# One graph attention layer and one product-key attention layer: DVE's work for a head cut into pieces, one behind each row sum

## The chip, the cores and the metric

The kernel runs on one core of a Trainium2 chip. The metric is the device time of one execution in microseconds (us), the median of several runs. Engines are PE (matrix products), ACT (activations), DVE (vector work), POOL (here: indirect gathers) and SP (plain transfers).

## The reference

For 2048 nodes of 128 features, two layers are added to x. The second is fed from the first, node tile by node tile.

```python
# layer 1, graph attention, 4 heads of 32
h = (layernorm(x) @ W).reshape(n, 4, 32)
e = leaky_relu(src[:, :, None] + dst.T[None]);  e = where(adj > 0, e, -9e15)
x = x + layernorm(softmax(e) @ h) * gamma + beta
# layer 2, product-key attention, 8 heads, on xn = layernorm(x)
q = xn @ Wq * 128 ** -0.5
sim = einsum(xn @ Wq_pk, pk_keys)               # 2 halves of 128 scores for each head
scores, idx = top_k(sim, 16)                    # of each half
final, pk = top_k(scores0 + scores1, 16)        # of their 256 sums
w = softmax(final);  index = idx0 + 128 * idx1 + 16384 * head
k = sum_j w_j * keys_table[index_j];  v = sum_j w_j * values_table[index_j]
x = x + softmax(causal(q @ k.T)) @ v @ Wo
```

## The kernel before

Rows of nodes are cut into 16 tiles of 128. Each engine runs its own program, written out by hand, and waits on semaphores. A body (one tile, `t`) has eight heads (`h`), so there are 128 heads in all; `SPANS` says which tiles share a loop (1 to 3, 9 to 11, 13 to 14; the others are single).

In a head, several jobs of different age go on side by side:

- **Rows.** POOL issues 16 indirect gathers (L356); gather k brings, for each of 128 nodes, one line of 256 numbers (key and value) into `rows[:, k]`. The ring holds just one head: gathers k to k+3 of the next head wait for `row_free`, raised by DVE behind rows 3, 7, 11 and 15, and the first one for `idx_ready`. ACT scales rows 0 and 1 into two sums (`start_sums`, L514), DVE adds rows 2 to 15 (`combine`, L1128, "the row sums"), even rows into `acc`, odd ones into `acc_odd`, and `combine_end` (L1138) adds both.
- **Choice, two heads ahead.** `choose_a` (L1149 to L1192): eight best of each half of `sim`, their places, the next eight, the 54 candidate sums (`pair`), the sixteen best of these. ACT then spreads `pos` (`choice_copies`, L466 `posx`, L467, and the exp of the weights L468). `choose_b` (L1204 to L1219): compare (L1205), multiply (L1208), sum up (L1215) and offset, which gives `idx`. ACT scales the weights (`weights`, L475) behind `idx_ready`.
- **Attention over the tiles so far.** Scores of head h-1 (PE L856, one to four groups of 512 columns, tiles 0-3, 4-7, 8-11, 12-15), row maximum (`row_max`, L1226, L1236), exp (ACT L482), transposition in groups of four blocks and copy to `pt` (L437), products (PE L867), `o_t`, projection, `add_head` (L1249). In `attend_copies` ACT puts `choice_copies` behind the first copy (one group) or the second (two groups and more); in heads with `norm_now` (0 and 4 of tiles 1 to 7, 4 of tile 0) they come ahead of all copies.
- **Graph layer, tiles 0 to 7.** Each head makes one head of the graph layer of a tile ahead: mask (`graph_start`, L1071), logits, relu (ACT L443), `graph_piece` (L1083), exp (L450), products. Two graph tiles are finished per body, in heads 0 and 4 (`graph_end_a`, `graph_end_b`, with a sqrt on ACT whose function table has to be loaded). Head 5 normalizes the next tile (`norm_stats`, `front_b`).

The order of DVE in a head before: row maximum, graph pieces 0 and 1, `add_head`, rows 2 and 3, the choice down to the second eight, row 4, two small products, row 5, `pair`, row 6, top eight, row 7, last places, graph pieces 2 and 3, in heads 3 and 7 the whole mask, rows 8 to 10, `graph_end_a`, compare, row 11, multiply, row 12, sum up, row 13, offset, rows 14 and 15, `combine_end`, first half of the next row maximum. `mark` counts `dve_step` up, and DVE waits for it where it reads what it wrote; `link` does both.

## Time and profile before

| | us |
|---|---|
| median of 3 runs | 2776.46 (2775.98 to 2788.41) |
| the profiled execution, its own time | 2783.07 |
| its span | 2781.2 |
| busy: DVE, POOL, PE, ACT | 2150.1, 2038.5, 1962.1, 1372.0 |
| L1128, row sums, 1792 of them | 859.1 |
| L356, gathers, 2048 of them | 2010.9 |

Rows of a timeline give start, duration, engine, line, operation, output and inputs, and in brackets how long the engine was idle before and who ended that. A row of waits gives who waited for whom, the sum in us, how often, and the longest.

### The profile page before, as it was taken

What the parts mean: (1) busy time and instruction counts of PE and PEld (TensorE: products, weight loads), DVE (VectorE), ACT (ScalarE), POOL (GpSimd) and SP (SyncE); (2) the same over time, 40 slices, a digit from 0 to 9 for tenths busy, and PEclk for the clock granted to TensorE, in tenths of its full rate; (3) what the DMA queues carried; (4) which work ended last, traced back from release to release, by engine and by line L of the source; (5) the groups of instructions that cost most, each with busy time, mean ns of one, the idle gap of its engine ahead of it and who ended that gap; (6) DMA issues with size and microseconds to landing.
All of it is one profiled execution on the core that took longest, in us unless ns stands there. A gap on an engine that the chain in (4) does not pass through costs nothing.

```text
span 2781.2 us, 38958 instructions
## 1 busy us (share of the span) xinstructions
PE 1962.1 (71%) x9122; PEld 1468.9 (53%) x9122; DVE 2150.1 (77%) x8138; ACT 1372.0 (49%) x3050; POOL 2038.5 (73%) x2058
## 2 busy tenths in 40 slices
PE   5677777778788888788746665666666666676766
PEld 4455555556566666566634443444445445454545
DVE  6587887878887888888877777777777777787773
ACT  3456665566656666666553433333343343434433
POOL 3377777777777777777777777777777777777773
PEclk9567776777777887887767777776777888788887
DMA  3133333333333333333333333333333333333331
GB/s 88 55 116 116 104 116 116 116 116 109 108 118 116 116 117 110 110 116 101 104 104 106 103 105 104 103 106 103 105 102 106 104 105 105 104 103 103 105 104 56
DMA packets 106170, 292.34 MB, mean 105 GB/s; under 512 B 33664, under 2 KB 37504, under 8 KB 103808
## 3 DMA queue, kind: packets, MB, share of 16 engines
q0 software_dynamic: 98304, 268.57, 33.2%
q1 hardware_dynamic: 6944, 20.54, 2.2%
q10 hardware_dynamic: 736, 1.26, 0.2%
q8 instruction: 55, 0.90, 0.1%
q14 instruction: 131, 1.07, 0.1%
HBM read 289.18 MB, written 1.05 MB: 104 GB/s over the span
## 4 chain that ended last, share of the span: by engine, by line
POOL 46%; issue 24%; PE 12%; DVE 7%; DMA 6%; ACT 4%; POOLq 1%; DVEq 0%; ACTq 0%; PEldq 0%
POOL rows L356 46%; DMA rows<-kv,idx 5%; PE p_c L830 2%; PE p_o L867 2%; PE p_x L792 2%; PE p_s L856 2%; DVE acc_odd L1128 1%; PE p_c L760 1%; ACT pt L437 1%; PE p_c L966 1%; DVE acc L1128 1%; DVE max_half L1226 0%; PE p_c L844 0%; PE p_s L823 0%; ACT k_t L443 0%
## 5 line engine op out<-in xcount | busy, mean ns | idle before, releaser
L356 POOL DMA_INDIRECT rows<-kv,idx x2048 | 2010.9, 982 | 645.5 <-issue 611.6
L867 PE MATMUL p_o<-pt,v 128*128 128x128 f32 x2560 | 518.9, 374 | 213.3 <-ACT pt L437 213.0
L1128 DVE SCALAR_TENSOR_TENSOR acc_odd<-rows,wgt,acc_odd 128x256 f32<-128x256 f32 x896 | 429.0, 479 | 233.5 <-DMA rows<-kv,idx 231.5
L867 PEld LDWEIGHTS p_o<-pt,v 128*128 128x128 f32 x2560 | 467.8, 277 | 264.9 <-ACT pt L437 264.9
L1128 DVE SCALAR_TENSOR_TENSOR acc<-rows,wgt,acc 128x256 f32<-128x256 f32 x896 | 430.1, 480 | 223.7 <-DMA rows<-kv,idx 170.0
L792 PE MATMUL p_x<-cst,prob 128*128 128x128 f32 x1280 | 273.2, 372 | 215.2 <-ACT prob L482 214.7
L856 PE MATMUL p_s<-k_t,q_t 128*128 128x512 f32 x640 | 384.7, 740 | 27.9 <-PE p_o L867 18.2
L437 ACT ACTIVATE pt<-p_x 128x512 f32<-128x512 f32 x560 | 318.5, 593 | 115.4 <-PE p_x L792 108.9
L792 PEld LDWEIGHTS p_x<-cst,prob 128*128 128x128 f32 x1280 | 216.4, 195 | 234.3 <-issue 136.4
L830 PEld LDWEIGHTS p_c<-k_t,pt 128*128 128x128 f32 x1920 | 307.6, 243 | 29.4 <-ACT pt L437 21.6
L830 PE MATMUL p_c<-k_t,pt 128*128 128x32 f32 x1920 | 301.1, 313 | 9.3 <-ACT pt L437 9.1
L466 ACT ACTIVATE posx<-pos 128x864 uint16<-128x864 uint32 x128 | 117.8, 920 | 257.3 <-DVE pos L1192 257.3
L856 PEld LDWEIGHTS p_s<-k_t,q_t 128*128 128x128 f32 x640 | 138.6, 237 | 178.3 <-issue 177.6
L792 PE MATMUL p_x<-cst,v 128*128 128x128 f32 x960 | 168.8, 318 | 66.0 <-issue 27.5
L482 ACT ACTIVATE prob<-p_s,neg_max 128x1024 f32<-128x1024 f32 (+1 forms) x224 | 192.8, 866 | 37.9 <-DVE neg_max L1232 37.8
L792 PEld LDWEIGHTS p_x<-cst,v 128*128 128x128 f32 x960 | 137.2, 176 | 99.7 <-issue 55.2
L823 PE MATMUL p_s<-k_t 128*128 128x512 bf16 x240 | 108.1, 450 | 89.7 <-DVE umax L1083 83.0
L1083 DVE CUSTOM_DVE_ANT_0 v<-k_t,p_s 128x512 f32<-128x512 f32 x240 | 153.9, 678 | 14.4 <-ACT k_t L443 14.3
L475 ACT ACTIVATE wgt<-wgt,wrec 128x16 f32<-128x16 f32 x128 | 39.0, 305 | 254.9 <-DVE idx L1218 254.9
L1226 DVE TENSOR_REDUCE max_half<-p_s 128x1 f32<-128x1024 f32 (+1 forms) x128 | 134.5, 1084 | 14.5 <-issue 9.7
L491 ACT ACTIVATE o_t<-p_o 128x128 f32<-128x128 f32 x128 | 35.4, 276 | 209.8 <-PEq L870 209.6
L443 ACT ACTIVATE k_t<-p_s 128x512 f32<-128x512 f32 x240 | 130.7, 598 | 11.0 <-PE p_s L824 10.8
(169 smaller groups left out, 2810.5 us busy)
## 6 DMA issues: line engine op xcount, KB each, us to landing
rows<-kv,idx POOLq DMA_INDIRECT x2048, 2.8
v<-adj SPq DMA_DIRECT2D x16, 1024.0 KB, 4.9
x<-x SPq DMA_DIRECT2D x4, 256.0 KB, 4.7
out<-x SPq DMA_DIRECT2D x16, 64.0 KB
rows<-wqpk ACTq DMA_DIRECT2D x1, 512.0 KB, 10.5
rows<-keys ACTq DMA_DIRECT2D x1, 512.0 KB, 14.3
wq_s<-wq SPq DMA_DIRECT2D x1, 512.0 KB, 14.5
wo_s<-wo SPq DMA_DIRECT2D x1, 512.0 KB, 15.9
```

The costliest lines, as they stand in the source:

```text
L356: nc.gpsimd.indirect_dma_start(out=rows[:, k, :], out_offset=None, in_=kv, in_offset=bass.IndirectOffsetOnAxis(ap=idx[:, h, k:k + 1], axis=0),
L437: nc.scalar.activation(pt[:, n % 2, :], p_x[:, n % 2, :], ACT.Copy).then_inc(x_free, 1)
L443: nc.scalar.activation(relu[:, c % 2, :], p_l[c % 2], ACT.Relu, scale=1.0 / ALPHA - 1.0).then_inc(relu_ready, 1)
L466: nc.scalar.activation(posx[:], pos[:].unsqueeze(2).to_broadcast([P, TOPK, NC]), ACT.Copy)
L482: nc.scalar.activation(prob[:, start:end], p_s[:, start:end], ACT.Exp, bias=neg_max[:, b:b + 1], accum_out=psum_row[:, b, i:i + 1]).then_i ...
L792: last = nc.tensor.transpose(bank[:, i * P:(i + 1) * P], source[:, (4 * g + i) * P:(4 * g + i + 1) * P], ident)
L830: blocks(u[p % 2], NT, lambda m, block_t: nc.tensor.matmul(p_c[:, 0:GD], block_t, h_all[:, m, j * GD:(j + 1) * GD], start=(m == 0), stop=( ...
L856: last = nc.tensor.matmul(bank, q_t[:, h % MH, :], k_t[:, c, h % MH, :], start=True, stop=(c < chunks - 1))
L867: blocks(prob, 4 * chunks, lambda m, block_t: nc.tensor.matmul(p_o[:, 0:P], v[:, m, h % MH, :], block_t, start=(m == 0), stop=(m == 4 * ch ...
L1083: nc.vector.tensor_tensor_reduce(u[b][:, c * BANK:(c + 1) * BANK], relu[:, c % 2, :], p_l[c % 2], 1.0, LOWEST, ALU.add, ALU.max, umax[:, c ...
L1128: ins = nc.vector.scalar_tensor_tensor(to, rows[:, k, :], wgt[:, h, k:k + 1], to, ALU.mult, ALU.add)
L1226: return mark(nc.vector.tensor_reduce(max_half[:, i:i + 1], p_s[:, start:end], AX_X, ALU.max))
```

## The change

DVE's program of a head is written out anew. The helpers `choose_a` and `choose_b` no longer take row sums into themselves; they are cut into parts (`choose_first` to `choose_low`, `index_match` to `index_end`), and the body puts one part behind each of the rows 2 to 15. Graph piece 2 moves behind row 10, piece 3 behind row 11; the mask is made in four quarters behind rows 9, 12, 13 and 14; `choose_low`, which raises `top_ready`, stands behind row 9, the compare behind row 12 (behind 13 in heads that end a graph tile), and `index_end`, which raises `idx_ready`, behind row 15. On ACT, `weights` moves behind `graph_relu` of the next head. The arithmetic is the same.

```diff
@@ ACT, body
                     if h < pieces:
                         graph_exp(t, h)
+                    if h + 1 < pieces or pieces == MH:
+                        graph_relu(t, h + 1, (0, 1))
                     if choose:
                         weights(t, h + 2)
-                    if h + 1 < pieces or pieces == MH:
-                        graph_relu(t, h + 1, (0, 1))
@@ DVE, helpers
+            def mask_quarter(g, par, c):
+
+                cols = slice(c * BANK, (c + 1) * BANK)
+                if c == 0:
+                    dve.wait_ge(adj_in, g * 16 + 16)
+                last = mark(nc.vector.tensor_scalar(mask[par][:, cols], adj_s[:, cols], 0.0, MASKED, ALU.is_le, ALU.mult))
+                if c == 3:
+                    dve.wait_ge(dve_step, last)
+                    dve.sem_inc(adj_free, 1)
+                    dve.sem_inc(mask_ready, 1)
+            def choose_first(t, h):
...
+                for f in range(2):
+                    found[0][f] = mark(nc.vector.max(value[:, f, 0:8], s[f]))
+            def choose_place(h, f):
...
+                mark(nc.vector.max_index(besti[:, f, 0:8], value[:, f, 0:8], s[f]))
+                found[1][f] = mark(nc.vector.match_replace(rest[:, f, :], value[:, f, 0:8], s[f], LOWEST))
+            def choose_low(t, h):
+
+                b = h % 2
+                mark(nc.vector.tensor_scalar(neg_top[:, b:b + 1], top[:, b, 0:1], -1.0, None, ALU.mult))
+                dve.wait_ge(dve_step, paired[0])
+                link(nc.vector.max(top[:, b, 8:16], prest[:]))
                 nc.vector.max_index(pos[:, 8:16], top[:, b, 8:16], prest[:]).then_inc(top_ready, 1)
@@ DVE, body
-                    combine(t, h, range(2, 4))
+                    combine(t, h, (2,))
                     if h == 5 and nxt:
                         norm_stats(x1[:, t + 1, :])
-                    if h < 6 or nxt:
-                        choose_a(t, h + 2, fill=True)
-                    else:
-                        combine(t, h, range(4, 8))
-                    if h < pieces:
-                        graph_piece(t, h, (2, 3))
-                    if pieces == MH and (h == GH - 1 or h == MH - 1):
-                        graph_start(2 * t + (2 if h < GH else 3), int(h < GH))
-                    combine(t, h, range(8, 11))
+                    if choose:
+                        choose_first(t, h + 2)
+                    combine(t, h, (3,))
+                    if choose:
+                        choose_place(h + 2, 0)
+                    combine(t, h, (4,))
...
+                    combine(t, h, (9,))
+                    if choose:
+                        choose_low(t, h + 2)
+                    if masks:
+                        mask_quarter(g, int(h < GH), 0)
+                    combine(t, h, (10,))
+                    if h < pieces:
+                        graph_piece(t, h, (2,))
+                    combine(t, h, (11,))
+                    if h < pieces:
+                        graph_piece(t, h, (3,))
                     if h == 5 and nxt:
                         front_b(t + 1)
+                    combine(t, h, (12,))
+                    if masks:
+                        mask_quarter(g, int(h < GH), 1)
                     if end is not None:
                         graph_end_a(end, int(h == 0))
-                    if h < 6 or nxt:
-                        choose_b(t, h + 2, fill=True)
-                    else:
-                        combine(t, h, range(11, 15))
+                    elif choose:
+                        index_match(t, h + 2)
+                    combine(t, h, (13,))
...
                     combine(t, h, (15,))
+                    if choose:
+                        index_end(t, h + 2)
                     combine_end(t, h)
```

## Rows read from the trace of the kernel before

**Rows 1.** The page, part 1: busy time of each engine, share of span, instructions.
```profile
PE 1962.1 (71%) x9122; PEld 1468.9 (53%) x9122; DVE 2150.1 (77%) x8138; ACT 1372.0 (49%) x3050; POOL 2038.5 (73%) x2058
```

**Rows 2.** POOL's line L356 by itself: durations, idle time before it, landing.
```profile
L356 POOL DMA_INDIRECT rows<-kv,idx x2048: 942/949/2004, 111.0 to 2745.0; - x187
...
  issue: 611.6, 1937
  DVE acc_odd L1128: 33.5, 110
...
DMA to landing us min/median/max: 2.6/2.8/4.4
```

**Rows 3.** Timeline of POOL, single gathers.
```profile
110.97 1.15 POOL L356 DMA_INDIRECT rows<-kv,idx  x1 [21.46 <-issue]
...
354.06 1.71 POOL L356 DMA_INDIRECT rows<-kv,idx  x1 [0.30 <-issue]
...
715.25 1.36 POOL L356 DMA_INDIRECT rows<-kv,idx  x1 [0.30 <-issue]
...
773.12 2.00 POOL L356 DMA_INDIRECT rows<-kv,idx  x1 [0.30 <-issue]
...
2086.96 1.12 POOL L356 DMA_INDIRECT rows<-kv,idx  x1 [0.30 <-issue]
...
2089.64 0.94 POOL L356 DMA_INDIRECT rows<-kv,idx  x1 [0.30 <-DVE acc_odd L1128]
...
2745.00 0.94 POOL L356 DMA_INDIRECT rows<-kv,idx  x1 [0.30 <-issue]
```

**Rows 4.** Busy time of each engine in two stretches: stretch, length, engines (instructions), clock, DMA.
```profile
111.00:1447.00 1336.00, 1021.91 (x5102) 779.57 (x5102) 1091.70 (x4268) 815.88 (x1772) 1023.84 (x1025) 0.76 0.38 113
1447.00:2746.00 1299.00, 849.64 (x3535) 616.23 (x3535) 985.92 (x3662) 502.06 (x1185) 987.09 (x1024) 0.79 0.36 104
```

**Rows 5.** Timeline of DVE around the same gathers, and one head of tile 11.
```profile
354.42 1.23 DVE L1071 TENSOR_SCALAR v<-v 128x2048 bf16<-128x2048 f32 x1
...
715.19 0.60 DVE L1208 TENSOR_TENSOR hot<-hot,pidx 128x864 uint16<-128x864 uint16 x1
...
773.07 1.23 DVE L1071 TENSOR_SCALAR v<-v 128x2048 bf16<-128x2048 f32 x1
...
2083.88 0.48 DVE L1154 MAX8 best<-sim 128x8 f32<-128x128 f32 x2
...
2086.23 0.47 DVE L1128 SCALAR_TENSOR_TENSOR acc<-rows,wgt,acc 128x256 f32<-128x256 f32 x1
...
2086.76 0.48 DVE L1128 SCALAR_TENSOR_TENSOR acc_odd<-rows,wgt,acc_odd 128x256 f32<-128x256 f32 x1
...
2089.87 0.48 DVE L1128 SCALAR_TENSOR_TENSOR acc<-rows,wgt,acc 128x256 f32<-128x256 f32 x1 [0.39 <-DMA rows<-kv,idx]
...
2099.55 1.22 DVE L1226 TENSOR_REDUCE max_half<-p_s 128x1 f32<-128x1024 f32 x1
```

**Rows 6.** DVE's waits in the stretch 111 to 1447.
```profile
DVE acc_odd L1128 <- DMA rows<-kv,idx: 88.8, 102, 3.6
DVE acc L1128 <- DMA rows<-kv,idx: 51.5, 82, 2.2
```

**Rows 7.** DVE's waits in the stretch 1447 to 2746.
```profile
DVE acc_odd L1128 <- DMA rows<-kv,idx: 141.8, 222, 2.2
DVE acc L1128 <- DMA rows<-kv,idx: 118.3, 224, 2.8
```

**Rows 8.** Timeline of ACT: posx in tile 11 and in tile 12.
```profile
2089.52 0.92 ACT L466 ACTIVATE posx<-pos 128x864 uint16<-128x864 uint32 x1 [4.31 <-DVE pos L1192]
...
2332.45 0.92 ACT L466 ACTIVATE posx<-pos 128x864 uint16<-128x864 uint32 x1 [3.76 <-DVE pos L1192]
```

**Rows 9.** Timeline of PE: scores of the same two heads.
```profile
2093.19 3.95 PE L856 MATMUL p_s<-k_t,q_t 128*128 128x512 f32 x6 [0.28 <-PE p_o L867]
...
2338.29 3.70 PE L856 MATMUL p_s<-k_t,q_t 128*128 128x512 f32 x8 [0.28 <-PE p_o L867]
```

More of the change, by code:

```diff
@@ L1138, in combine_end, with halves_of @@
                 nc.vector.tensor_tensor(even, even, acc_odd[:, h % 2, :], ALU.add).then_inc(acc_ready, 1)
-            def choose_a(t, h, fill=False):
-                def row(k):
-                    if fill:
-                        combine(t, h - 2, (k,))
+            value, index = best[:, 0], best[:, 1]
+            found = [[None, None] for _ in range(3)]
+            paired = [None]
+            def halves_of(h):
+                return [sim[:, (h // 2) % 2, h % 2, half, :] for half in range(2)]
+            def choose_first(t, h):
                 if h % 2 == 0:
@@ L1151, in choose_a @@
                 dve.nop(nofuse=True)
-                s = [sim[:, (h // 2) % 2, h % 2, half, :] for half in range(2)]
-                value, index = best[:, 0], best[:, 1]
-                m = [mark(nc.vector.max(value[:, f, 0:8], s[f])) for f in range(2)]
+                s = halves_of(h)
                 for f in range(2):
-                    dve.wait_ge(dve_step, m[f])
-                    mark(nc.vector.max_index(besti[:, f, 0:8], value[:, f, 0:8], s[f]))
-                m = [mark(nc.vector.match_replace(rest[:, f, :], value[:, f, 0:8], s[f], LOWEST)) for f in range(2)]
@@ L1179, in choose_a, with choose_top @@
                     at += ni * nj
-                row(6)
-                dve.wait_ge(dve_step, last)
+            def choose_top(h):
+                b, sums = h % 2, pair[:, 0, :]
+                dve.wait_ge(dve_step, paired[0])
+                link(nc.vector.max(top[:, b, 0:8], sums))
+                paired[0] = mark(nc.vector.match_replace(prest[:], top[:, b, 0:8], sums, LOWEST))
+                mark(nc.vector.max_index(pos[:, 0:8], top[:, b, 0:8], sums))
+            def choose_low(t, h):
@@ L1214, in choose_b, with index_end @@
                 with nc.allow_low_precision(reason="whole numbers below 2**14, one of them not zero"):
-                    last = mark(nc.vector.tensor_reduce(idx[:, w, :], hot[:], AX_X, ALU.add))
-                row(13)
-                dve.wait_ge(dve_step, last)
+                    paired[0] = mark(nc.vector.tensor_reduce(idx[:, w, :], hot[:], AX_X, ALU.add))
+            def index_end(t, h):
+                w = h % MH
+                dve.wait_ge(dve_step, paired[0])
                 nc.vector.tensor_scalar(idx[:, w, :], idx[:, w, :], float(w * NKEYS * NKEYS), None,
@@ L1219, in choose_b, with choose_a @@
                                         ALU.add).then_inc(idx_ready, 1)
-                row(14)
+            def choose_a(t, h):
+                choose_first(t, h)
+                for f in range(2):
+                    choose_place(h, f)
+                for f in range(2):
+                    choose_second(h, f)
+                for f in range(2):
+                    choose_place_second(h, f)
+                choose_pairs(h)
+                choose_top(h)
+                choose_low(t, h)
@@ L1222, in row_max_half, with choose_b @@
+            def choose_b(t, h):
+                index_match(t, h)
+                index_pick(t, h)
+                index_sum(t, h)
+                index_end(t, h)
             def row_max_half(t, h, chunks, i):
```

86 lines of the change are left out of this document (53 added, 33 removed).

## The prediction

> **What bounds the kernel now.** I read the page first. POOL is busy 73% of the span and DVE 77% [rows 1], which doesn't say which of them sets the end, so I asked for POOL's one line, L356, by itself. It issues 2,048 gathers, and between any two of them stands the same pause: 611.6 us over 1937 of them, put down to nothing that it waited for; the median gather takes 949 ns [rows 2]. The first starts at 110.97 after a pause of 21.46, the last at 2745.00 [rows 3]. (The 110 pauses put down to a row sum, 33.5 us, are 0.305 too: no wait.) So (611.6 - 21.46) / 1936 = 0.305 us of pause and 0.949 of work, 1.254 per gather and 20.06 per head of 16. 2,047 such steps are 2567 us; the stretch from 110.97 to 2745.00 is 2634. POOL never stood waiting for an index or for a free row: **all of the missing 67 us are gathers that took longer than the median**. The two halves of POOL's stretch say the same: 1023.84 us busy for 1,025 gathers is 51.1 over 949 ns each, and 987.09 for 1,024 is 15.3 over [rows 4]. So the span is 111 (start) + 2567 + 67 (long gathers) + 36 (after the last one began).
>
> **What makes a gather long.** I laid POOL's timeline beside DVE's. The gather at 2086.96 took 1.12: the row sum begun at 2086.76 ended 0.28 into it, and 0.28 + 0.83 is 1.11. The one at 715.25 took 1.36: the product L1208 ended 0.54 in, and 0.54 + 0.83 = 1.37. The one at 2089.64 took 0.94, with the next row sum beginning 0.23 into it and running beside it [rows 3, 5]. So a gather needs something at its very beginning (about 0.949 - 0.83 = 0.12 in) that a DVE instruction with two SBUF inputs holds until it ends; one that starts later does no harm. The whole mask is worse: at 773.07 it began 0.05 ahead of a gather that then took 2.00, and at 354.42, 0.36 into a gather, it still stretched it to 1.71, that is to 0.12 behind the mask's end [rows 3, 5]. The Trainium skill ("SBUF — State Buffer", the rule on the shared port pair) says that a DVE instruction with two SBUF inputs contends with a GpSimd instruction that reads SBUF, and that one in a 2-port mode, which a tensor_scalar can enter, locks it out until about 115 ns after its end; this trace agrees with both, with 0.12 for the mask.
>
> A row sum that waited for its landing is safe: landing is 2.8 us after the gather's start [rows 2], two gathers and 0.3, so the sum runs from about 0.2 to 0.7 of a gather. Only a **late** sum can be in progress at 0.12. It hits when it begins between 0.36 ahead of that gather and 0.07 into it, 0.43 of 1.254, and costs 0 to 0.42, mean 0.21: 0.43 / 1.254 x 0.21 = 0.072 us for a late sum whose position is by chance. Of 896 sums in each half, 102 + 82 waited for a landing in the first [rows 6] and 222 + 224 in the second [rows 7]: 712 and 450 were late. Without masks (13 of them at about 1.0) the first half has 38 us for 712, 0.054 each; the second 15.3 for 450, 0.034 each. That is all the change can act on, as long as POOL doesn't begin to wait.
>
> **The change, part by part.**
>
> 1. *Masks.* 13 whole masks inside POOL's stretch become 52 quarters. Removed: 13 x 1.0 = 13 us. A quarter is about 1.23 / 4 + 0.05 = 0.35 us, an estimate from the whole one; it can hold a gather up by 0 (between the two sensitive points) to 0.35. Three of the four stand in segments with a hot product or a row-9 tail, which push something across the next gather's beginning; I take 0.12 each, 6 us. Net **-7**, bounds -13 and +5.
>
> 2. *The choice cut into segments.* Between row 3 and row 4 stand now 2.35 us of choice in one piece (2083.88 to 2086.23 [rows 5]), so row 4 begins 2.83 behind row 3 where the gathers are 1.25 apart: 1.6 late in every head, and the next rows still late. With a piece behind each row, five sums and that choice are 5 x 0.48 + 2.35 = 4.75 us for five gathers of 6.27: DVE gains 0.3 per row instead of losing 1.5 at once. A head that begins on time stays on time to row 13. The longest segments, the graph pieces behind rows 10 and 11 and the reduction behind row 14, fill a gather or go a little over it. That removes the late rows 4 to 8, at best all but the heads that begin late: first half 38 to perhaps 15, second 15 to 5.
>
> 3. *The same cut makes other things late.* The tail of the choice, which lets ACT begin posx, moves from behind row 7 to behind row 9: two gathers. In the head of [rows 8] row 8 lands at 2089.87 [rows 5], row 9 so at 2091.1, and sum and tail take about 1.0: posx at 2092.2, not 2089.52, 2.7 later. ACT already waits there (4.31 us ahead of 2089.52 [rows 8]), and what is queued behind it on ACT moves with it: in tiles 8 to 15 the copies of pt for score groups 2 and 3, therefore PE's last products, the scores (3.95 us from 2093.19 [rows 9], then from about 2095.9 to 2099.9) and DVE's row maximum; in heads 0 and 4 of tiles 1 to 7 the square root with its two table loads, the graph exp, relu and start_sums. With three groups the scores end before DVE wants their second half (2099.55 + 1.22 = 2100.8 [rows 5]), so nothing is lost. With four groups (tiles 12 to 15) the way from posx to the scores is 2338.29 - 2332.45 = 5.8 us, not 3.7 [rows 8, 9], and row 2 of the next head begins 2 to 3 us late. Heads 1 and 6 get the same from the q_t and xn_t copies. A head that begins 2.5 us late is late for 8 rows at 0.3 each. My estimate of late rows: first half 600 instead of 712, second half 440 instead of 450.
>
> 4. *Price of a late row.* Until now late sums come in bunches, chained at 0.4, of which only one can meet a gather's beginning. Apart from each other they come nearer to 0.072. I take 0.065 in the first half: 600 x 0.065 = 39, where there were 38; and 0.055 in the second: 440 x 0.055 = 24, where there were 15.3. Bounds: 0.034 to 0.072 on 500 to 1,400 late rows, 17 to 101 us.
>
> 5. *Weights behind relu on ACT; index_end behind row 15.* The index comes 2.5 us later, but POOL needs it a whole head after it is made (20 us), so that costs nothing; without that cover it would be 2.5 per head. On ACT the weights would wait there with relu behind them; now relu runs in that wait and DVE's pieces (0,1) have it in time. Zero. The head's first start_sums are covered by row 0's landing. Order of the prologue and the tail of the last head are as before: the 111 and the 36 stay.
>
> Sum of the long gathers: 39 + 24 + 6 = 69 where 67 were, +2 to +3 us. The profiled execution's own time is 2783.07, 1.87 over its span and 6.6 over the median; the forecast is 2783.07 + 3 = 2786 in a profile and **2779** as a median.
>
> **Rivals.** One half percent, 14 us, is about what a measurement of this kernel can tell from no change.
>
> *A. Sums lock to the landings (faster).* If heads begin on time nearly everywhere, late rows fall to some 400 and only mask quarters and hot products still hit: 400 x 0.06 + 6 = 30 us, 37 less, 2740. For it: sums that waited cost nothing; segments of 0.4 to 0.8 fit in a gather; DVE is busy 77% of the span, so it can catch up [rows 1]. Against: heads 1 and 5 begin late because of ACT's chain, which the change lengthens. It takes fewer than some 650 late rows in all to be faster by 0.5%.
>
> *B. The later posx makes most rows late (slower).* One mechanism: with row 2 about 3 us late in every head, 9 rows of each head are late by chance positions: 128 x 9 x 0.072 = 83, + 6 is 89, 22 more than now: 2798. It decides once over 1,050 rows are late. For it: posx is what ACT waits for most; against: in tiles 8 to 11 the slack just covers it.
>
> *C. The circle row 9, posx, scores, row maximum, row 9 gets longer than a head.* With four groups: sum and tail 1.1, posx to scores 3.7 to 5.8, scores 3.7, their mask 0.2, second half maximum and what follows 2.0, rows 2 to 8 with segments about 7 (an estimate, 7 x 0.48 + 2.35 + 1.3): 17.7 to 19.8 us, against 20.06. Six scores took 3.95 and eight 3.70 [rows 9], 0.66 and 0.46 each: at the slower rate eight take 5.3, and the circle up to 21.4. If it is 20.8, every head of tiles 12 to 14 adds 0.7 to DVE's lateness until the ring of rows makes POOL wait, and the lateness left at the end is added to the span: up to 24 x 0.7 = 17 us, 2794, or 2810 together with the late rows that it makes.
>
> *D. Every mask quarter holds a gather up for its whole length.* Each of 52 quarters might hold up a gather by its whole 0.35: 18 us instead of 13, and the masks turn from gain to +5: 2779 + 12 = 2791. The Trainium skill ("SBUF — State Buffer", shared port pair) speaks for it, as the other engine blocks until the end of the instruction; the trace so far shows whole holds only where the mask was in progress at the beginning or the end of the gather's work.
>
> **From here to the numbers.** My forecast (within 0.5%) 0.42, A 0.29, B 0.15, C 0.07, D 0.07. D's 2791 lies partly within 14 us of the median. Faster 0.28, same 0.44, slower 0.28. The range from A's 2740 to C's 2810 leaves out 0.2; the forecast's own is 2766 to 2792.
>
> **What would show it.** Right: POOL's pause is 0.30 everywhere and none is put down to an index; gathers of 2.00 are gone; posx waits for pos for more than 257 us; fewer sums are late in rows 4 to 8 but more in rows 2 and 3 of tiles 12 to 15; the second half's POOL time grows by some 8 us and the first's falls by some 6. Wrong: POOL busy time under 1975 us (A), over 2030 (B), or pauses over 0.4 us (C).

## The result and the profile after

| | before | after |
|---|---|---|
| median of 5 runs (range), us | 2781.32 (2775.98 to 2788.41) | 2754.29 (2751.63 to 2761.40) |
| ratio, 95% interval | | 0.9908 [0.9884, 0.9932] |
| profiled execution, own time | 2783.07 | 2753.95 |
| its span | 2781.2 | 2752.1 |

The changed kernel is 0.9% faster: about 27 us, against a forecast of no difference (2779, its own range 2766 to 2792). A second comparison gave 0.9912 [0.9898, 0.9925].

The page's row of busy times after:

```profile
PE 1926.2 (70%) x9122; PEld 1429.6 (52%) x9122; DVE 2187.8 (79%) x8180; ACT 1370.2 (50%) x3050; POOL 2012.6 (73%) x2058
```

DVE does 38 us more [rows 1], the price of smaller pieces, and POOL 26 less with the same 2,048 gathers. POOL's gather line by itself says where that went:

```profile
L356 POOL DMA_INDIRECT rows<-kv,idx x2048: 942/949/1375, 107.2 to 2715.4; - x187
...
  issue: 598.1, 1897
  DVE acc_odd L1139: 45.7, 150
```

The median gather is 949 ns as before, but the longest is 1.375 us, not 2.00 [rows 2]. As before, the pauses put down to a row sum are of the usual length (45.7 / 150 = 0.305). The pauses after the first are still 0.30 each, so POOL still waits for nothing. The stretches of POOL's work, cut at the same point of the program as [rows 4] (stretch, length, then busy time and instructions of PE, PE's loads, DVE, ACT, POOL, then clock, DMA share, GB/s):

```profile
107.00:1417.00 1310.00, 1005.83 (x5102) 756.40 (x5102) 1117.63 (x4306) 819.42 (x1771) 997.61 (x1025) 0.77 0.39 115
1417.00:2716.00 1299.00, 836.14 (x3535) 605.95 (x3535) 998.79 (x3665) 496.90 (x1186) 987.14 (x1024) 0.79 0.36 104
```

POOL's time over 949 ns per gather (called **held** from here on) is 997.61 - 972.7 = 24.9 us in the first half, where it was 51.1, and 987.14 - 971.8 = 15.4 in the second, where it was 15.3. The gain is one thing: 26 us of holds in tiles 0 to 7 and none later. The rest of the span's 29.1 is the first gather, at 107.2 instead of 111.0, less 0.6 in the tail. That start lay between 105 and 113 us in the kernels below, without order, so nothing is claimed for it.

DVE's waits after, first half and then second half (who waited for whom, sum in us, times, longest):

```profile
DVE acc L1139 <- DMA rows<-kv,idx: 45.9, 95, 2.9
...
DVE acc_odd L1139 <- DMA rows<-kv,idx: 28.0, 90, 1.1
```

```profile
DVE acc L1139 <- DMA rows<-kv,idx: 75.3, 162, 1.8
DVE acc_odd L1139 <- DMA rows<-kv,idx: 74.8, 162, 1.8
...
DVE max_half L1264 <- PE p_s L856: 45.5, 39, 2.9
```

95 + 90 sums waited for a landing in the first half and 162 + 162 in the second, so by the prediction's count 711 and 572 sums were late, where 712 and 450 had been [rows 6, 7]. **By that count there are more late sums than before, and fewer and shorter holds.** The count takes in sums that are only a little late, which can't reach the next gather's beginning. Counted as sums that begin over 3.3 us after their gather's start (0.6 after they could), 599 and 271 were late before and 467 and 379 after: fewer in the first half, more in the second, 870 and 846 in all.

One head of tile 12 shows how. Its row 2 begins late, as forecast. DVE's timeline, row 2 and row 5:

```profile
2295.49 0.48 DVE L1139 SCALAR_TENSOR_TENSOR acc<-rows,wgt,acc 128x256 f32<-128x256 f32 x1 [0.22 <-DVE x L1287]
...
2298.13 0.47 DVE L1139 SCALAR_TENSOR_TENSOR acc_odd<-rows,wgt,acc_odd 128x256 f32<-128x256 f32 x1
```

and POOL's beside it:

```profile
2298.47 0.95 POOL L356 DMA_INDIRECT rows<-kv,idx  x1 [0.30 <-issue]
```

The first seven sums did not wait; the eighth, at 2302.55, waited 0.22 for its landing: with a piece between them the sums still come faster than the gathers, so DVE catches up. None of the seven met a gather where it hurts (the sum at 2298.13 ended 0.13 into the gather at 2298.47, just at the sensitive point). Being late is only a ticket; where in the 1.25 us the sum falls decides.

To count that, I laid each gather beside the DVE instruction in progress 0.12 us after its start. The sums (us held, both halves; my own count, which ends within a microsecond of the rows above):

| held under | before | after | change |
|---|---|---|---|
| row sums | 40.6 (255 of them over 0.03) | 26.7 (190) | -13.9 |
| masks | 13.0 | 5.9 | -7.1 |
| compare and multiply | 13.7 | 8.5 | -5.2 |

The row sums' part fell from 28.4 to 13.1 in the first half and rose from 12.2 to 13.6 in the second. Told apart by row (late is over 0.6 us; held in us, both halves):

| row | late before | held before | late after | held after |
|---|---|---|---|---|
| 2, 3 | 91 | 3.3 | 200 | 7.0 |
| 5, 6 | 196 | 17.0 | 159 | 5.1 |
| 4, 7, 8 | 275 | 6.7 | 219 | 7.5 |
| 9 to 15 | 308 | 13.7 | 268 | 7.1 |

**Most of the row sums' gain, 11.9 us, lies in rows 5 and 6.** In the kernel before they cost 0.087 us for each late sum, all others 0.035. The head of [rows 5] shows why. Its row 3 was on time:

```profile
2083.47 0.48 DVE L1128 SCALAR_TENSOR_TENSOR acc_odd<-rows,wgt,acc_odd 128x256 f32<-128x256 f32 x1 [0.73 <-DMA rows<-kv,idx]
```

and row 5 follows at 2086.76, 3.29 us later. DVE's work between the two (the 2.35 us of choice, row 4, the two small products) has a fixed length, and row 3 begins at a fixed point of POOL's period of 1.254 because it waited for its landing. So row 5 begins at a fixed point too, here 0.20 us ahead of the gather at 2086.96, which it holds. In the kernel before 78 heads have row 3 on time (begun within 0.25 of when it could), and in 57 of them row 5 begins 0.10 to 0.33 ahead of a gather; by chance it would be 14. The changed kernel has a piece of the choice ahead of row 3 and other work between these rows; only 22 heads have row 3 on time, and in none of them does row 5 begin there. So before, this was a fixed bad place, not chance.

### The profile page after: what moved, and what is told of

Read it like the earlier page. It is cut to its first block, busy times and chain, and to the rows that moved or that the text cites. A ratio compares the mean times of both kernels' runs of the same rounds, so it can differ in the third digit from the quotient of the medians.

```text
span 2752.1 us, 39000 instructions
## 1 busy us (share of the span) xinstructions
PE 1926.2 (70%) x9122; PEld 1429.6 (52%) x9122; DVE 2187.8 (79%) x8180; ACT 1370.2 (50%) x3050; POOL 2012.6 (73%) x2058
## 4 chain that ended last, share of the span: by engine, by line
POOL 33%; issue 21%; PE 17%; DVE 15%; ACT 7%; DMA 6%; POOLq 0%; ACTq 0%; DVEq 0%; PEldq 0%
POOL rows L356 33%; DMA rows<-kv,idx 6%; PE p_o L867 5%; PE p_s L856 4%; DVE acc_odd L1139 3%; PE p_c L830 2%; DVE acc L1139 2%; PE p_x L792 1%; DVE besti L1182 1%; ACT pt L437 1%; DVE rest L1172 1%; DVE max_half L1264 1%; DVE best L1177 1%; PE p_c L966 1%; DVE idx L1233 1%
## 5 line engine op out<-in xcount | busy, mean ns | idle before, releaser
L356 POOL DMA_INDIRECT rows<-kv,idx x2048 | 1985.1, 969 | 644.1 <-issue 598.1
L792 PE MATMUL p_x<-cst,prob 128*128 128x128 f32 x1280 | 249.8, 348 | 170.0 <-ACT prob L482 169.2
L830 PEld LDWEIGHTS p_c<-k_t,pt 128*128 128x128 f32 x1920 | 293.0, 233 | 50.3 <-ACT pt L437 42.3
L830 PE MATMUL p_c<-k_t,pt 128*128 128x32 f32 x1920 | 290.2, 306 | 25.8 <-ACT pt L437 25.7
L792 PEld LDWEIGHTS p_x<-cst,prob 128*128 128x128 f32 x1280 | 197.0, 181 | 190.1 <-issue 109.7
L1264 DVE TENSOR_REDUCE max_half<-p_s 128x1 f32<-128x1024 f32 (+1 forms) x128 | 137.0, 1088 | 75.9 <-PE p_s L856 45.5
L792 PEld LDWEIGHTS p_x<-cst,v 128*128 128x128 f32 x960 | 134.5, 174 | 84.4 <-issue 42.8
L1094 DVE CUSTOM_DVE_ANT_0 v<-k_t,p_s 128x512 f32<-128x512 f32 x240 | 159.0, 681 | 23.7 <-ACT k_t L443 19.8
L1233 DVE TENSOR_REDUCE idx<-hot 128x16 uint32<-128x864 uint16 x128 | 132.1, 1032 | 0.0
## 6 DMA issues: line engine op xcount, KB each, us to landing
rows<-wqpk ACTq DMA_DIRECT2D x1, 512.0 KB, 11.1
wo_s<-wo SPq DMA_DIRECT2D x1, 512.0 KB, 15.3
```

The lines of the kernel that those rows point to most:

```text
L356: nc.gpsimd.indirect_dma_start(out=rows[:, k, :], out_offset=None, in_=kv, in_offset=bass.IndirectOffsetOnAxis(ap=idx[:, h, k:k + 1], axis=0),
L792: last = nc.tensor.transpose(bank[:, i * P:(i + 1) * P], source[:, (4 * g + i) * P:(4 * g + i + 1) * P], ident)
L830: blocks(u[p % 2], NT, lambda m, block_t: nc.tensor.matmul(p_c[:, 0:GD], block_t, h_all[:, m, j * GD:(j + 1) * GD], start=(m == 0), stop=( ...
L1094: nc.vector.tensor_tensor_reduce(u[b][:, c * BANK:(c + 1) * BANK], relu[:, c % 2, :], p_l[c % 2], 1.0, LOWEST, ALU.add, ALU.max, umax[:, c ...
L1233: paired[0] = mark(nc.vector.tensor_reduce(idx[:, w, :], hot[:], AX_X, ALU.add))
L1264: return mark(nc.vector.tensor_reduce(max_half[:, i:i + 1], p_s[:, start:end], AX_X, ALU.max))
```

## Experiments

Kernels named a_ are edits of the changed kernel, those named b_ of the kernel before. Each is compared with runs of the kernel before on the same chip, so the ratios compare across rows and the medians don't. Held is the time over 949 ns of all gathers of one profile (about 1 us more than by the stretches above). The median gather is 949 ns in the profiles of before, after and a_pair, but 946 or 947 in the others, which takes some 5 us off their held time though nothing there is held less. The last column is free of that: it adds up only gathers over 0.01 us longer than the median of their own profile.

| kernel | median, us | before there | ratio, 95% interval | held (first, second half) | over own median |
|---|---|---|---|---|---|
| before | | | | 67.4 (51.7, 15.7) | 68.8 |
| after | | | | 41.5 (25.8, 15.7) | 42.8 |
| b_quarters | 2766.23 | 2775.94 | 0.9964 [0.9950, 0.9978] | 51.1 (39.1, 12.1) | 57.5 |
| a_whole | 2763.40 | 2775.94 | 0.9957 [0.9943, 0.9973] | 47.1 (34.7, 12.5) | 53.9 |
| a_onepiece | 2754.46 | 2775.94 | 0.9922 [0.9905, 0.9938] | 41.1 (28.7, 12.4) | 48.2 |
| a_tail7 | 2750.52 | 2775.94 | 0.9900 [0.9880, 0.9921] | 35.9 (28.9, 6.9) | 42.0 |
| a_fill | 2761.21 | 2777.83 | 0.9945 [0.9928, 0.9962] | 44.7 (23.4, 21.3) | 51.8 |
| a_rowfill | 2803.62 | 2777.83 | 1.0098 [1.0072, 1.0124] | 61.0 (29.6, 31.4), and POOL waits | 66.0 |
| a_oneinput | 2727.33 | 2777.83 | 0.9825 [0.9795, 0.9854] | 11.5 (13.6, -2.1) | 18.6 |
| b_oneinput | 2738.24 | 2777.83 | 0.9864 [0.9834, 0.9894] | 23.4 (21.0, 2.4) | 28.2 |
| after_again | 2749.15 | 2773.97 | 0.9912 [0.9898, 0.9925] | 35.6 (24.0, 11.6) | 42.8 |
| tail7_again | 2746.21 | 2773.97 | 0.9903 [0.9886, 0.9920] | 32.5 (25.4, 7.1) | 39.6 |
| a_low8 | 2750.43 | 2773.97 | 0.9909 [0.9894, 0.9924] | 36.0 (23.3, 12.7) | 43.0 |
| b_act | 2773.36 | 2773.97 | 0.9996 [0.9987, 1.0005] | 59.1 (46.5, 12.6) | 66.3 |
| b_pieces | 2767.39 | 2784.22 | 0.9943 [0.9929, 0.9957] | 49.2 (33.1, 16.1) | 56.4 |
| a_pair | 2755.25 | 2784.22 | 0.9899 [0.9886, 0.9913] | 38.0 (24.7, 13.3) | 39.2 |
| b_later | 2761.51 | 2778.07 | 0.9941 [0.9926, 0.9957] | 43.8 (31.5, 12.4) | 50.5 |
| a_earlier | 2767.64 | 2778.07 | 0.9964 [0.9951, 0.9978] | 55.5 (37.7, 17.7) | 62.1 |

### Is it the two-input sum that holds a gather?

a_oneinput and b_oneinput replace the row sum, in the changed kernel and in the one before, by a reduction that has one SBUF input and also reads the whole row; the weighted sums are left out, so layer 2 doesn't get its values.

```diff
-                    ins = nc.vector.scalar_tensor_tensor(to, rows[:, k, :], wgt[:, h, k:k + 1], to, ALU.mult, ALU.add)
+                    ins = nc.vector.tensor_reduce(to[:, 0:1], rows[:, k, :], AX_X, ALU.max)
```

> The changed kernel with each of the row sums 2 to 15 replaced by a maximum over the gathered row, which has one SBUF input (the weighted sums are left out; waits and semaphores stay). If two SBUF inputs are what holds a gather, long gathers fall from 41 us by the 27 of the row sums to about 14 us, 2725 to 2729. If any DVE work beside a gather's beginning holds it, they stay near 41.

> The kernel before with the same replacement of the row sums by a maximum with one SBUF input (the weighted sums are left out). Two-input theory: long gathers fall from 67 us by 41 to about 26 us (masks 13, hot products 13), 2735 to 2740. Otherwise near 67.

The gather line of a_oneinput:

```profile
L356 POOL DMA_INDIRECT rows<-kv,idx x2048: 942/946/1392, 108.7 to 2686.4; - x187
```

and of b_oneinput:

```profile
L356 POOL DMA_INDIRECT rows<-kv,idx x2048: 942/947/1874, 112.6 to 2702.5; - x187
```

2686.4 - 108.7 is 2577.7, 11 over the 2567 of unheld steps; 2702.5 - 112.6 is 2589.9, 23 over. The holds under row sums are gone in both, and what is left is masks, products and, in the changed kernel, 4.6 us under `combine_end`, which also has two SBUF inputs. It isn't that the reductions keep away from the gathers' beginnings: 138 of them in a_oneinput and 150 in b_oneinput began 0.10 to 0.33 ahead of a gather, were still in progress 0.10 into it and had no instruction with two inputs or mask beside them; these gathers took 0.946 and 0.947 on average and at most 0.964. The Trainium skill ("SBUF — State Buffer", Who interferes with whom) says that on trn2 a tensor_reduce never contends for the pair, while a DVE instruction with two SBUF inputs does against a GpSimd instruction that reads SBUF; these two traces agree.

The difference of the two medians, 10.9 us, is, roughly, what masks and products give of the change's gain. The other 16 or so of the 27 stand and fall with the row sums (and with the start). This agrees with the table's split of 12.3 and 13.9, but is no sharp measurement: there are two executions of each, and the intervals of the two ratios overlap.

### Masks

b_quarters is the kernel before with quarters ahead of row 8 and behind rows 8, 9 and 10. a_whole is the changed kernel with the whole mask behind row 9.

```diff
-                    combine(t, h, range(8, 11))
+                    for k in range(8, 11):
+                        combine(t, h, (k,))
+                        if masks:
+                            mask_quarter(g, int(h < GH), k - 7)
```

```diff
-                        mask_quarter(g, int(h < GH), 0)
+                        graph_start(g, int(h < GH))
```

> The kernel before with the mask in four quarters (one ahead of row 8, one behind each of rows 8, 9, 10), nothing else changed. Theory T (gathers are held at their beginning by two-input row sums and products, and by masks; the gain of 27 us has three parts): masks from 13.0 to about 6 us of hold, so -7 us, 2774. Rival M (the gain is the masks' alone): -20 us or more, about 2757. Rival D (each quarter holds for its whole length): +5 us, 2786.

> The changed kernel with the whole mask again, in one piece behind row 9 of heads 3 and 7. Theory T: one gather of 1.9 to 2.0 us per mask again, +7 us, 2761, and a gain over the kernel before of 20 us that comes from row sums and products. Rival M: the gain is gone, 2775 to 2781.

The quarters alone are worth 0.36% (10 us, 6 to 14), whole masks in the changed kernel cost about 13 (0.9957 against 0.9908 and 0.9912). In the counts the masks hold 13.0 and 12.8 when whole and 5.1 and 5.9 in quarters. So 7 to 8 us is the masks' own, and quarters, which take 0.414 us at the median, hold 0.11 us on average over 56, though single ones hold 0.36.

### The places in the choice

a_onepiece puts the first part of the choice back between rows 3 and 4, all else as after. a_tail7 packs the choice denser, with its tail behind row 7 again, the graph pieces behind rows 8 and 9, compare, multiply, sum and offset behind 11 to 14. a_low8 moves only the tail one row up.

```diff
                     combine(t, h, (3,))
                     if choose:
+                        choose_first(t, h + 2)
                         choose_place(h + 2, 0)
-                    combine(t, h, (4,))
-                    if choose:
                         choose_place(h + 2, 1)
...
+                    combine(t, h, range(4, 7))
```

```diff
-                    combine(t, h, (9,))
-                    if choose:
                         choose_low(t, h + 2)
+                    combine(t, h, (9,))
```

and, of a_tail7, where its tail and its compare stand:

```diff
                         choose_top(h + 2)
-                    combine(t, h, (9,))
+                    combine(t, h, (7,))
                     if choose:
                         choose_low(t, h + 2)
...
-                    elif choose:
+                    combine(t, h, (11,))
+                    if choose:
                         index_match(t, h + 2)
```

> The changed kernel with the first part of the choice (down to the second eight, 2.35 us) in one piece behind row 3 again; pairs, top, tail, pieces and quarters stay where the change put them. If the cutting of the choice is what makes row sums hold less, the hold by row sums rises from 27 us towards 40 and the time by 8 to 13 us, to 2765. If the bunches are cheap and it is the moves behind row 7 that matter, it stays at 2754 within 4 us.

> The changed kernel with the choice still cut, but in denser segments, so that its tail stands behind row 7 (posx 2 gathers earlier), the compare behind row 11, graph pieces behind 8 and 9, quarters behind 9, 10, 12, 13, the offset behind row 14. If lateness from the later posx costs time at 0.03 us per late row, rows late by over 0.6 us fall from 846 by some 200 and the time by about 6 us, to 2748. If lateness as such is free and only the spacing of segments counts, it is 2754 or slower, as denser segments put late rows behind rows 3 to 5.

> The changed kernel with only the tail of the choice moved, from behind row 9 to behind row 8 (one gather, 1.25 us earlier; 1.2 us in one segment). Circle theory: row 2 in tiles 12 to 14 is late by 2 us instead of 3.4, some 60 to 100 fewer late rows in the second half, -2 to -3 us, 2751 to 2753. If the place of the tail doesn't matter: 2754 to 2756.

Cutting the first part, which looked like the heart of the change, gives less than these times can tell: 0.9922 [0.9905, 0.9938] in one piece, some 3 us above after. The profile shows more: 97 late sums over after's 846, and row sums that hold 31.5 us instead of 26.8, of which rows 5 and 6 have 10.9 instead of 5.1; over the own median it is held for 48.2 us against 42.8. That is less than the 8 to 13 us that were expected. a_tail7 and a_low8 can't be told from after. a_tail7's median is about 3 us lower in both comparisons by the ratio, and over the own median it is held for 42.0 and 39.6 us, after for 42.8 both times; its intervals overlap those of after, so it is at best a little faster.

tail7_again and after_again are the same two kernels once more:

> The changed kernel once more, beside the next ones on the same chip. All theories: 2752 to 2758; long gathers 38 to 45 us.

> The kernel with the tail of the choice behind row 7 (denser segments) once more, beside the changed kernel. The row-filler run showed that the circle from row 9 through posx, scores and row maximum back to row 9 is nearly as long as a head in tiles 12 to 14. If that lateness is what is left to take, this kernel is 3 to 6 us faster than the changed one; if the first look was chance, within 2 us of it.

### What lateness costs, and where it closes a circle

a_fill puts one reduction with a single SBUF input (1.03 us) before row 2 in each head; a_rowfill five of 0.31 us behind rows 2 to 6, each of which puts the next instruction off by about 0.23, as DVE's instructions overlap a little. They hold no gather themselves; they only make what follows later.

```diff
+                    with nc.allow_low_precision(reason="filler"):
+                        nc.vector.tensor_reduce(fill[:], iota[:], AX_X, ALU.max)
                     combine(t, h, (2,))
```

```diff
+                    with nc.allow_low_precision(reason="filler"):
+                        nc.vector.tensor_reduce(fill[:, 0:3], iota[:, 0:3, :], AX_X, ALU.max)
                     combine(t, h, (3,))
```

> The changed kernel with a filler on DVE of about 1.03 us (a maximum over iota, one SBUF input, result unused) ahead of row 2 in every head. Theory L (each late row sum costs what it costs now, 0.032 us): 1 us more of lateness per head makes some 3 to 4 more rows of each head late, 450 rows, +14 us, 2768. Theory S (one hold of 0.16 us per gather period of 1.254 us that DVE catches up): 128 x 1.03 / 1.254 x 0.16 = +17 us, 2771. If lateness is free as long as POOL doesn't wait: 2754.

> The changed kernel with five short fillers of about 0.2 us each (one SBUF input, result unused), one behind each of rows 2 to 6, so that DVE catches up more slowly. DVE's added time per head, about 1.0 us, is that of the filler run in one piece. Theory L (cost per late row, 0.032): late rows last longer, some 300 to 450 more, +10 to +14 us, 2764 to 2768. Theory S (cost per period caught up): the same lateness at the start of a head is caught up over more rows, holds nearly the same in number, 2754 to 2758, well below the filler in one piece.

a_fill costs 0.35% (about 10 us over after). Over its own median it is held for 51.8 us, 9.0 more than after, with 276 more late sums (846 to 1122): even here a late sum costs 0.031 us (35.1 us of row sum holds). a_rowfill adds little more DVE time, 1.15 us a head, and costs some 50 us (1.0098 against 0.9910). Its profile has two parts for that: POOL begins to wait for row sums, 25 us, and it is held for 66.0 us over its own median, 23 more than after, as 1,463 sums are late (46.7 us under row sums, again 0.032 each). Its gather line, and who POOL waited for:

```profile
L357 POOL DMA_INDIRECT rows<-kv,idx x2048: 941/947/3483, 112.4 to 2765.0; - x187
```

```profile
POOL rows L357 <- DVE acc_odd L1140: 74.1, 165, 3.1
...
ACT posx L467 <- DVE pos L1214: 415.8, 106, 7.3
DVE max_half L1265 <- PE p_s L857: 152.4, 58, 4.4
```

Of these 74.1 us most are the usual 0.305 pauses; some 24 us are over them (25 with the pauses put down to others). Row 2 is 13 us late on average in tiles 12 to 14, and the waits show the circle of rival C in its order: posx waits for the tail of the choice, DVE for the scores, POOL for the rows. That its head is then longer than 20.06 us, so that each head adds, is the reading that fits; a_fill, with nearly the same work added, has row 2 at 5.9 us late there and POOL never waits. The changed kernel (3.4 us late) stands not far from that edge: its posx waits 351 us and its row maximum 45.5 us for scores in the second half.

```profile
L466 ACT ACTIVATE posx<-pos 128x864 uint16<-128x864 uint32 x128 | 117.8, 920 | 351.2 <-DVE pos L1213 351.2
```

### Which place carries the rest

b_act makes only ACT's change in the kernel before:

```diff
-                    if choose:
-                        weights(t, h + 2)
                     if h + 1 < pieces or pieces == MH:
                         graph_relu(t, h + 1, (0, 1))
+                    if choose:
+                        weights(t, h + 2)
```

> The kernel before with only ACT's part of the change: the scaling of the weights behind relu of the next head. Prediction's step 5: zero, 2776 within 4 us. If ACT's order is what lowers DVE's lateness in tiles 0 to 7, 5 us or more are gained.

Nothing, to 0.1%.

b_pieces is b_quarters with graph piece 2 behind row 8 and piece 3 behind row 9; a_pair is after with both behind row 10.

```diff
                         combine(t, h, (k,))
+                        if h < pieces and k < 10:
+                            graph_piece(t, h, (k - 6,))
```

```diff
-                        graph_piece(t, h, (2,))
+                        graph_piece(t, h, (2, 3))
                     combine(t, h, (11,))
-                    if h < pieces:
-                        graph_piece(t, h, (3,))
```

> The kernel before with the mask in quarters, and graph piece 2 moved from behind row 7 to behind row 8, piece 3 to behind row 9; choice, compare and multiply as before. Theory (the gain in row sums of the first half comes from no longer putting one long stretch of work between two row sums): this takes a good part of the 14 us of row-sum holds away, so 5 to 10 us below the kernel with quarters alone, 2756 to 2762 beside a kernel before of 2776. Rival (the gain comes from the later tail of the choice and the later compare and multiply, or from nothing that a place decides): within 3 us of the kernel with quarters alone, 2763 to 2769. POOL waits nowhere under either.

> The changed kernel with graph pieces 2 and 3 together behind row 10, nothing else moved. Theory: one stretch of about 2.1 us between two row sums is back in seven heads of eight in tiles 0 to 6, the rows behind it come late again and the time rises by 5 to 10 us, to 2755 to 2760 beside 2776 before, all of the rise in the first half's gathers. Rival: within 3 us of the changed kernel, 2746 to 2753. POOL waits nowhere under either.

The theory that any long stretch between two sums is what costs fell: with both graph pieces together nothing comes back (0.9899). b_pieces went the theory's way by its median (0.9943 against 0.9964, intervals that overlap), but its row sums are held for 39.6 us where b_quarters has 37.7, so its profile doesn't bear that out. All kernels that leave the choice as it was keep the holds under rows 5 and 6: before 17.0 us, b_act 16.3, b_quarters 16.1, b_pieces 17.8 and b_later, below, 14.8, where after has 5.1 and after_again 5.2.

b_later adds to b_pieces compare, multiply, summing up and offset behind rows 12 to 15. a_earlier moves them in the changed kernel from there to rows 11 to 14, one row up. In heads that end a graph tile the compare goes up two rows, from behind row 13, and stands ahead of `graph_end_a` instead of behind it.

```diff
                 last = mark(nc.vector.tensor_tensor(hot[:], posx[:], iota[:], ALU.is_equal))
-                row(11)
+                row(13)
```

```diff
+                    if choose:
+                        index_match(t, h + 2)
                     combine(t, h, (12,))
...
-                    elif choose:
-                        index_match(t, h + 2)
+                    if choose:
+                        index_pick(t, h + 2)
                     combine(t, h, (13,))
...
-                            index_match(t, h + 2)
-                        index_pick(t, h + 2)
+                        index_sum(t, h + 2)
```

> The kernel with quarters and separated graph pieces (0.9943 of before), and in addition compare, multiply, summing up and offset each two rows later, behind rows 12, 13, 14 and 15, where the changed kernel has them. The tail of the choice stays behind row 7. Theory (the rest of the gain comes from compare, multiply and sum being moved away from the tail of the choice, so that fewer rows 11 to 14 are late): the gathers' time over 949 ns each falls from 49.2 by 6 to 10 us, ratio 0.990 to 0.992. Rival (it comes from the choice's own parts behind rows 7 to 9, cut apart): within 3 us of the kernel without it, ratio 0.993 to 0.996.

> The changed kernel with compare, multiply, summing up and offset each one row earlier (behind rows 11 to 14), all else in place. Theory: part of what their later place gave comes back, 3 to 8 us in the first half's gathers, ratio 0.992 to 0.994; in tiles 12 to 15 the compare may wait for ACT's spread of the indices, at most some 0.5 us per head. Rival (their place is worth nothing): ratio 0.990 to 0.9915.

a_earlier costs 0.54% against 0.9910, the mean of after's two ratios, which is some 15 us (after wasn't run beside it). Its held time rises by 14.0, or by 19 over the own median, and its start is 4.8 us later. POOL's stretches in it:

```profile
112.00:1424.00 1312.00, 1003.00 (x5013) 760.46 (x5076) 1102.61 (x4277) 814.88 (x1764) 1002.46 (x1017) 0.76 0.38 114
1424.00:2734.00 1310.00, 842.41 (x3516) 606.44 (x3562) 1009.34 (x3694) 497.90 (x1193) 995.89 (x1032) 0.78 0.36 104
```

1002.46 - 1017 x 0.949 is 37.3, and 995.89 - 1032 x 0.949 is 16.5: 53.8 by the rows, where after has 40.3. The count says where: row sums 36.3 (after 26.7), products 13.2 (8.5), `combine_end` 3.8 (0.9), masks 7.0 (5.9). In the first half the sums of rows 10 and 12 hold 3.9 us each, in after 1.4 and 0.5; row 14 holds 2.2 us alone and 4.0 more together with the mask quarter behind it (counted under masks), in after 0.4. More sums are late too: 1,000, where after has 846. And this wait of the first half is back, as the compare comes up early behind the tail of the choice (9.3 us over 6 waits in after, 33.0 over 26 before):

```profile
DVE hot L1218 <- ACT pidx L467: 29.7, 19, 5.7
```

The reverse edit doesn't give the gain by itself: b_later, with the tail still behind row 7, has 0.9941 where b_pieces has 0.9943. Its profile is held for 43.8 us instead of 49.2 (row sums 39.6 to 35.7, products 11.9 to 9.2), with 159 more late sums in the first half; its ratio doesn't confirm that. And a_tail7 has the same four steps behind the same rows 11 to 14 as a_earlier, with the tail, the graph pieces and most quarters one or two rows up, and loses nothing. Nor is it the wait for ACT by itself: over the whole kernel a_tail7 has 30.1 us of it, a_earlier 36.0 and after 15.0. So what a_earlier shows is not that row 12 is a good place for the compare, but that one row more or less, with all else in place, is worth about 15 us, half of what the whole change brought.

## Why the prediction was wrong

It forecast 2779 (2766 to 2792) and the result is 2754.29, 0.9% under before: outside the forecast's own range, inside the wide one of all rivals (2740 to 2810), on the side of rival A, but not by A's mechanism. By its own steps, for the profiled execution:

- **What bounds the kernel: right.** The span is start 107 + 2567 + held 41 + tail 36, POOL waits nowhere, and the medians of gather and pause are unchanged. It carries through the experiments: against after, the holds over the own median rise by 11.1 in a_whole, 9.0 in a_fill, 23 (and 25 of waits) in a_rowfill and 19 in a_earlier, and the times by about 13, 10, 50 and 15.
- **Masks, -7 (bounds -13 and +5): right**, 13.0 to 5.9; b_quarters and a_whole bear it out alone. There were 14 whole masks and 56 quarters beside gathers, not 13 and 52; a quarter takes 0.414 us, not 0.35, and holds 0.11, not 0.12. Rival D is out.
- **The cut of the choice removes late rows 4 to 8: right in direction, too large in size.** Rows 4 to 8 had 471 late sums and 23.7 us of holds before, 378 and 12.6 after; the step hoped for nearly all of them. Late sums from rows 2 and 3 and a row 4 that is on average as late as before in tiles 1 to 7 (2.5 and 2.6 us; 4.1 in a_onepiece) kept it from that.
- **The later posx: right.** It waits 351 us in all. In tile 12 posx at 2323.89 is followed by scores at 2329.70, the forecast 5.8 us, and row 2 is 3.4 late in tiles 12 to 14, a little over the forecast 2 to 3.
- **Number of late sums, 600 and 440: wrong, 711 and 572** by the prediction's own count. Too hopeful in both halves; at its price this would have made the kernel slower. The count was also of the wrong thing, as a sum late by under 0.6 us meets no gather's beginning; of those that can, 599 became 467 in the first half and 271 became 379 in the second.
- **Price of a late sum, 0.065 and 0.055: the step that failed.** Held time without masks is 24.9 - 5.9 = 19.0 us over 711, 0.027, in the first half, and 15.4 over 572, 0.027, in the second. The step said 39 + 24 = 63; it is 34, and 0.027 lies under its lower bound of 0.034. The step held that late sums in bunches are cheap, and that spreading them out brings them up to a price by chance of 0.072. Both parts of that are off.
  - *The price by chance is 0.03, not 0.072.* In after, sums that begin 0.3 ahead of a gather stretch it by 0.05, at 0.2 ahead by 0.16, at 0.13 ahead by 0.22. From 0.10 to 0.05 ahead the mean is only 0.12, from 0.05 to 0.02 ahead it is 0.02 (before, 11 of them, 0.12), and from there on it is zero. Summed over all positions and divided by the 1.254 of a period, that is 0.030 us in after's profile and 0.033 in before's; one late sum in five would hold a gather by over 0.03, and by 0.16. The prediction had the window reach 0.07 beyond the gather's start, and the hold 0.42.
  - *The sums before were dearer than chance, not cheaper.* 255 holds on 870 late sums, 29%, 0.047 each, because rows 5 and 6 stood in a bad place. After stands at chance: 190 on 846, 22%, 0.032 each. So to cut the bunches up brought the price down to chance, where the step had it rise.
- **No term for compare and multiply.** They held 13.7 us before and 8.5 after. The sum had them inside the price of a late row; the prediction named the hot product as a thing that hits [rows 3, 5] and gave it no line in the sum; the placing moved it by 5 us.
- **ACT's order and index_end, zero: right** for ACT, b_act 0.9996. The pause of POOL shows no wait for `idx` beyond the one at the start.
- **Rivals.** A's sign came true, its lock did not: it wanted fewer than 650 late sums for a gain of 0.5%, and there are 1,283 by that count. B's point of decision, 1,050 late sums, was passed with 1,283, and the kernel is faster, because the price is less than half of B's 0.072; before had 1,162 by the same count, so the point was passed before the change. C didn't happen here; a_rowfill shows what looks like it. Of what would show it, the second half's POOL time growing by 8 and the first's falling by 6 was wrong: 0 and -26.

So the gain has three parts by the count: rows 5 and 6 taken out of their fixed bad place (11.9 us), masks in quarters (7.1), products (5.2); the other rows, more late sums in rows 2 and 3 and fewer behind row 8, come to 2. For the first, the kernels that keep the old choice keep these holds and none of them is under 0.9941, and a_onepiece, where the choice stands in one piece again but with other work behind it, has about half of them back. A kernel that moves row 5 and nothing else wasn't run. What stays open is the rest of the order. In a_earlier rows 9 to 15 cost 17.9 us for 408 late sums, 0.044 each, in after 7.1 for 268, 0.027. Such sums follow each other at distances that the pieces between them fix, and POOL steps by a fixed 1.254, so the same reading as for row 5 suggests itself, but for these rows it is argued and not shown. Another buffer for `acc_odd`, outside SBUF, which would take the second SBUF input away, wasn't tried.

## What to carry to other kernels

Where one engine's instructions are stretched by another's, count the stretches by what stands beside them, and price them from the rows at several positions before pricing by chance. Then look for fixed places: take an instruction that waits for the other engine, add up the work from it to each later one, and see where that falls in the other engine's period. Row 5 stood 3.29 us behind such a one, 0.2 ahead of a gather, in 57 of 78 heads. Moving the compare, multiply and sum by one row was worth 15 us in one order and nothing in another, so such places have to be tried together, as no sum over averages sees them. Before shifting a step later in a loop, add up the circle that it closes: 1.15 us of added work per head on DVE cost some 50 us, half of it by waits of POOL at the end of such a circle, where 1.03 us cost 10.

## What the hardware showed that was not expected

A sum that begins at the same moment as a gather doesn't hold it, although it is in progress 0.12 us into it. POOL and DVE at 476.80 after, one row of each:

```profile
476.80 0.94 POOL L356 DMA_INDIRECT rows<-kv,idx  x1 [0.30 <-issue]
```

```profile
476.80 0.47 DVE L1139 SCALAR_TENSOR_TENSOR acc_odd<-rows,wgt,acc_odd 128x256 f32<-128x256 f32 x1
```

Sums that begin within 0.02 ahead of a gather left it at 0.948 on average (31 of them), and those from 0.01 to 0.05 into it at 0.949 (28). What decides is thus who was first at about the gather's start, and what counts 0.12 later is only whether the sum has ended.

A hold can also be handed on. The longest gather of a_rowfill took 3.48 us:

```profile
2744.94 3.48 POOL L357 DMA_INDIRECT rows<-kv,idx  x1 [0.31 <-issue]
```

```profile
2744.75 0.48 DVE L1140 SCALAR_TENSOR_TENSOR acc_odd<-rows,wgt,acc_odd 128x256 f32<-128x256 f32 x1
...
2747.13 0.48 DVE L1140 SCALAR_TENSOR_TENSOR acc_odd<-rows,wgt,acc_odd 128x256 f32<-128x256 f32 x1
```

From 2744.75 on, seven row sums follow each other at 0.4 us, each begun before the last has ended, and the gather ends 0.82 behind the end of the seventh. This is rare: in before it happened three times (a row sum handing on to the multiply behind it, 1.52 to 1.53 us), in after never, and many other overlapping pairs didn't do it. What tells them apart wasn't found.
